# Local attention in eight slots per unit: projections one slot later, other turns, another order within a slot

### What does this kernel compute?

```python
h = shift_token(x)
q, k, v = split(h @ wqkv)                 # 128 -> 3 * 512
q, k = l2norm(q) * qs, l2norm(k) * ksc
q, k = rotary_xpos(q, k)
o = local_attention(q, k, v)              # windows of 64 look back one window
x = x + o @ wo
h = layernorm(shift_token(x)) * lg + lb
a, g = split(h @ w1 + b1)                 # 2 * 341
x = x + (a * gelu(g)) @ w2 + b2
```

### What was edited?

Projections of a unit go one slot later. Queries (part 0) and keys (part 1) are turned in slots 4 and 6 for the first tile (before: 3 and 5) and 6 and 10 for the second (before: 6 and 8), counted from the slot of the unit's turn_h. The item rstd_f goes one slot later. Within a slot, shift and turn_o come ahead of turn_p, out_o ahead of pv, and hidden ahead of all that is not ranked. No instruction is added, removed or resized.

```diff
@@ schedule_d
-        place(at + 15, ("shift", q), ("rstd_f", q))
+        place(at + 15, ("shift", q))
+        place(at + 16, ("rstd_f", q))
         place(at + 16, ("norm_f", q))
...
         place(at, ("turn_h", q))
         for t in range(TPS):
             for part in range(3):
-                place(at + 1 + 3 * t + part, ("project", q, t, part))
-            for part in range(2):
-                place(at + 3 + 3 * t + 2 * part, ("turn_qk", q, t, part))
-    rank = ('score', 'exp', 'turn_p', 'pv')
+                place(at + 2 + 3 * t + part, ("project", q, t, part))
+            for part, n in enumerate(((4, 6), (6, 10))[t]):
+                place(at + n, ("turn_qk", q, t, part))
+    rank = ('score', 'exp', 'shift', 'turn_o', 'turn_p', 'out_o', 'pv', 'hidden')
```

### What did one profiled run look like?

The page is one execution under the profiler, slowest core; times in us unless marked ns, Lnnn a source line. Parts: engine busy times, 40 slices in busy tenths (PEclk is TensorE's granted clock), DMA queues, the critical chain, the costliest instruction groups (busy, mean ns, idle before and its releaser), DMA issues. The chain is left out here.

```text
span 2234.3 us, 40732 instructions
## 1 busy us (share of the span) xinstructions
PE 1956.0 (88%) x9638; PEld 1244.9 (56%) x9638; DVE 1724.2 (77%) x4069; ACT 1644.0 (74%) x5239; POOL 1267.5 (57%) x2137
## 2 busy tenths in 40 slices
PE   4999999999999999999996794769976898988886
PEld 2555555555555555555554572346543666666665
DVE  4999999899899989999995435268875666666674
ACT  3888888888888888888884241479944788777874
POOL 2566776677677667676776432069865433443340
PEclk9999999999999999999998897779997999999999
DMA  1000000000000000000000501112220000000000
GB/s 45 1 1 4 12 9 4 3 17 4 5 11 10 4 3 17 4 4 12 8 1 4 167 24 42 31 38 104 95 98 13 1 1 1 1 1 1 1 1 20
DMA packets 30509, 45.93 MB, mean 21 GB/s; under 512 B 9352, under 2 KB 21904, under 8 KB 29952
## 3 DMA queue, kind: packets, MB, share of 16 engines
q1 hardware_dynamic: 29008, 40.52, 5.7%
q0 software_dynamic: 1248, 2.59, 0.3%
HBM read 39.34 MB, written 5.32 MB: 20 GB/s over the span
## 5 line engine op out<-in xcount | busy, mean ns | idle before, releaser
L405 ACT ACTIVATE a_prob<-a_scores,a_negmax 128x256 f32<-128x256 f32 x1536 | 704.9, 477 | 121.1 <-DVE a_negmax L506 98.4
L506 DVE TENSOR_REDUCE a_negmax<-a_scores 128x2 f32<-128x512 f32 x768 | 521.9, 680 | 59.6 <-PE a_scores L628 44.1
L628 PE MATMUL a_scores<-a_km,a_qT 32*128 32x512 f32 x1536 | 436.0, 646 | 18.0 <-issue 9.2
L639 PE MATMUL a_heads<-a_prob,a_diag 128*128 128x256 f32 x1536 | 397.4, 392 | 42.9 <-DVE a_acc L514 41.3
L639 PEld LDWEIGHTS a_heads<-a_prob,a_diag 128*128 128x128 f32 x1536 | 274.6, 191 | 187.7 <-issue 94.5
L308 POOL TENSOR_TENSOR a_diag<-ident,a_rowinv 128x256 f32<-128x256 f32 x384 | 244.2, 636 | 170.1 <-DVE a_rowinv L547 162.3
L405 ACT ACTIVATION_READ_ACCUMULATOR a_prob<-a_scores,a_negmax 128x1 f32 x1536 | 322.2, 210 | 0.0
L628 PEld LDWEIGHTS a_scores<-a_km,a_qT 32*128 32x128 f32 x1536 | 115.8, 184 | 142.9 <-issue 109.2
L1374 DVE TENSOR_TENSOR_SCAN c_state<-c_decay,c_psD 128x1024 f32<-128x1024 f32 x64 | 146.1, 2286 | 34.6 <-PE c_psD L1477 23.2
L1238 POOL TENSOR_TENSOR c_du<-c_state,c_c_row 128x1024 f32<-128x1024 f32 x64 | 151.2, 2365 | 34.0 <-DVE c_state L1374 24.7
L486 DVE SCALAR_TENSOR_TENSOR a_sums<-a_prob,a_rowinv,a_sums 128x256 f32<-128x256 f32 x288 | 137.6, 478 | 0.1
(11 more groups left out here) (286 smaller groups left out, 4202.1 us busy)
## 6 DMA issues: line engine op xcount, KB each, us to landing
c_c_row<-c_rows SPq DMA_DIRECT2D x32, 512.0 KB, 3.6
a_w<-in_a_w SPq DMA_DIRECT2D x12, 256.0 KB, 2.6
b_w<-in_b_w SPq DMA_DIRECT2D x1, 2816.0 KB, 14.7
a_rows<-in_a_rows SPq DMA_DIRECT2D x12, 128.0 KB, 2.0
b_w<-in_b_w SPq DMA_DIRECT2D x1, 1536.0 KB, 17.7
d_wqkv<-in_d_wqkv SPq DMA_DIRECT2D x2, 768.0 KB, 5.7
b_rows_in<-in_b_blank SPq DMA_DIRECT2D x1, 1518.0 KB, 8.8
b_packed<-b_rows_in SPq DMA_DIRECT2D x5, 264.0 KB, 4.2
```

Of the source, the lines that this page charges most:

```text
L405: ins = a.activation(prob[part % RING][:, c, :], psS[part % 2][:, c, :], ACT.Exp, bias=negmax[part % 2][:, c:c + 1], accum_out=rowsum[part ...
L506: v.tensor_reduce(negmax[part % 2][:, hs], psS[part % 2][:, hs, :], AX.X, ALU.max, negate=True).then_inc(s["negmax_ready"], 1)
L628: p.matmul(psS[part % 2][:, h * BH:(h + 1) * BH, :], qT[u][rows, t * P:(t + 1) * P], km[u][rows, c:c + BH, :], start=True, stop=True)\
L639: ins = p.matmul(psH[:, t, :], diag[part % RING][:, h, :], prob[part % RING][:, h * BH + 1, :], start=(j == 0 and h == 0), stop=(j == HG - ...
```

### What were the times without the change?

| what | value |
|---|---|
| median of 3 runs | 2242.54 us (2240.66 to 2250.02) |
| the profiled execution's own time | 2236.31 us |
| its span in the trace | 2234.3 us |
| last stage's start, from the busy tenths by slice | about 1700 us |
| 1965 to 1998 us: TensorE busy | 29.36 us of 33, granted clock 1.00 |
| the same, weight loads | 22.29 us |
| the same, VectorE, ScalarE, GpSimd busy | 22.43, 26.10, 13.97 us |

### Faster or slower?

New time over old: 0.9752, so faster.

The changed kernel takes 2189.37 us (median of 4 runs, 2186.22 to 2197.54) against 2241.68 us of the kernel before (median of 4 too). By the medians that is 52 us less, 2.3%; the ratio estimated from all the runs is 0.9752, with a 95% interval of 0.9728 to 0.9776.

The account below looks back on a forecast made before the run. TensorE was taken to bound the last stage; 2.4 us less waiting per unit over 15 units gave 36 us, less some 6 for ScalarE's fuller slot: 2212 us against 2242.54, range 2194 to 2236.

Parts of the forecast that it names:

- TensorE sets the pace: Last stage: in a stretch of 33 us TensorE is busy for 29.36, ScalarE 26.10, VectorE 22.43; TensorE's idle time can be won.
- The wait for the heads: Last stage, TensorE waiting for the normalised heads: the first projection's VectorE chain now follows the normalising, so 1.3 us per unit go.
- The wait for the key copies: Last stage, TensorE waiting for copies of turned keys: the second key turn gets a projection behind it, so 0.6 us per unit go.
- the wait for the psQ bank behind the hidden blocks: Last stage, TensorE waiting for a bank: a turn behind and a shorter VectorE chain ahead remove about 0.5 of 1.5 us per unit.
- ScalarE's fuller slot: Slot 6 of the last stage: key copies and a square between the GELUs and next exponentials give back some 6 us.
- The sum of 30 us: Whole kernel: 2.4 us per unit over 15 units of the steady part, 36 us, less some 6 us taken back.
- The strongest way to a slower kernel: Slot 7: 1.8 us more ScalarE work delays exponentials, the next unit's scores wait for their bank; net 1 us per unit, about 2258 us.

### Why the gain was forecast, and why it was too small

**The main cause of the 52 us.** Work was put where TensorE does not have to wait for it; nothing was removed. TensorE walks its list in order and is the pacing engine, and before it stood still 4.14 us in every unit of 32.30 us: 1.43 for the normalised heads, 1.94 for a psQ bank behind the hidden blocks (pieces of the feed-forward part's first product), 0.77 for the copies of turned, that is transposed, keys. After, 0.74 are left and a unit takes 28.90 us. That is 46.7 us in the middle of the stage, from the first to the last turn of heads; 9.4 us more come from the start ahead of it, and the end gives 1.7 back. It is the slots that do it: with the order within the slots put back the kernel took 2191.86 us, and the kernel before with the new order alone 2243.47 us, no different from before.

**TensorE sets the pace: right.** The forecast read this from 29.4 us of busy time in 33; in the changed kernel TensorE is busy for 32.3 of 33 us.

**The wait for the heads goes, because the first projection's chain on VectorE now follows the normalising: right.** With the projections alone put back in their old slots (2214.95 us) this wait came back, 1.0 us of idle time per unit; with the turns put back instead (2274.29 us) it stayed away. The forecast took it as 1.3 us from the idle time; from start to start it cost 1.43.

**The wait for the key copies goes, because a projection now stands behind the turn of the second tile's keys: right.** With this turn alone put back the wait came back, 0.6 us of idle time (0.77 from start to start), and the kernel took 2209.25 us.

**Of the wait for the psQ bank behind the hidden blocks about 0.5 us goes: this term was mis-sized.** 1.20 us went, from 1.94 to 0.74. The forecast gave two reasons: a projection with a shorter VectorE chain stands ahead of the hidden blocks, and a turn fills part of the wait. Neither move does much alone: 1.7 us were left with the projections later and the turns in their old slots, and 1.80 with the turns moved and the projections in their old slots. Only both together brought it to 0.74. What the forecast missed is that the turn of the first tile's keys, when it goes behind the hidden blocks, takes ScalarE's two key copies from ahead of the GELU that ends this wait (1939.41 and 1940.01 us before, with the GELU at 1944.14) to behind it (1929.23 and 1929.82 after, with the GELU at 1928.50). From the first hidden block to the GELU it is 2.43 us before and 1.76 after. This turn was not moved by itself, so its share is read from the traces and not measured.

**ScalarE's fuller slot gives 6 us back: wrong, nothing came back.** The key copies and a square did move between the GELUs and the next exponentials, but the scores' wait for their bank stayed at 0.2 us per unit, 2.0 us over 12 units after and 1.9 over 9 before. The forecast booked the move of the copies as a loss alone, while it is part of the gain at the bank. And it did not set against ScalarE's added 1.8 us what TensorE has more to do in the same two slots, a turn of 0.44 and a projection of 0.86 us; that this is why nothing came back is likely, but was not tried by itself.

**The sum of 30 us put the start of the stage at nothing.** It multiplied 2.4 us by 15 units and took 6 off. In the middle 3.40 us per unit went, 46.7 us together and 10.7 more than the 36 of the sum: the bank's share is the larger part, and the idle rows understate what the waits cost (3.3 against 4.14 us per unit). With the 6 us that were not given back, 9.4 us of the start, and 1.7 us lost at the end, the 30 become the 54.4 us that lie between the two profiled executions.

The start was not looked at. There TensorE waited 4.34 us for the first unit's keys of the first tile and, ten microseconds later, 4.35 us for those of the second tile. In the second wait its clock fell. The granted clock is the column behind GpSimd's busy time; 1.00 is 2.4 GHz and 0.50 is 1.2 GHz. The stretch with the wait before, and single microseconds of it and around it:

```profile
1700.60:1710.60 10.00, 5.07 (x14) 2.98 (x14) 1.87 (x6) 3.25 (x9) 4.03 (x3) 0.66 0.01 2
...
1699.00:1700.00 1.00, 1.00 (x6) 0.94 (x5) 0.86 (x2) 0.26 (x1) 0.59 (x1) 0.50 0.00 0
1702.00:1703.00 1.00, 0.00 (x0) 0.00 (x0) 0.00 (x0) 0.00 (x0) 1.00 (x1) 1.00 0.00 0
1704.00:1705.00 1.00, 0.03 (x1) 0.03 (x1) 0.00 (x0) 0.00 (x0) 0.91 (x1) 0.50 0.00 0
1712.00:1713.00 1.00, 1.00 (x2) 0.15 (x1) 0.85 (x2) 0.15 (x1) 0.61 (x1) 0.50 0.00 0
1714.00:1715.00 1.00, 1.00 (x9) 0.92 (x8) 0.84 (x2) 1.00 (x6) 0.00 (x0) 1.00 0.00 0
```

and the same place after, 20 to 30 us behind the stage's first matmul:

```profile
1716.20:1726.20 10.00, 7.25 (x38) 4.52 (x36) 5.63 (x15) 6.64 (x21) 5.30 (x4) 1.00 0.01 2
```

In both kernels the clock rises some 20 us behind the stage's first matmul. Before, TensorE then stands still for the keys, the clock falls while it does, and the work up to about 1713 us runs at the lower level. After, the clock stays up. These are the two waits before, and what stands in the second one's place after, where scores have come ahead of the turn:

```profile
1694.32 1.12 PE L2049 MATMUL d_psT<-ident,d_qk 128*128 128x128 f32 x4 [4.34 <-POOL d_qk L1777]
...
1704.97 1.12 PE L2049 MATMUL d_psT<-ident,d_qk 128*128 128x128 f32 x4 [4.35 <-POOL d_qk L1777]
```

```profile
1718.73 0.27 PE L2061 MATMUL d_psS<-d_mask,d_identb 128*128 128x256 bf16 x1 [1.82 <-ACT d_prob L1819]
...
1720.58 0.66 PE L2050 MATMUL d_psT<-ident,d_qk 128*128 128x128 f32 x4 [0.92 <-POOL d_qk L1778]
```

**The strongest way to a slower kernel was not the one that lay near.** The forecast named exponentials so late that the scores wait for their bank, which did not come. What the later projections do need is later turns: with the projections moved and the turns left in their old slots the kernel took 2274.29 us, 1.4% slower than before, since TensorE then waited for GpSimd's rotated keys (1.7 us) and queries (1.0 us) in every unit.

### What carries over to other kernels?

Where several engines walk one list, an item's slot has to leave its operands the time that their chain takes on the other engines, counted in the pacing engine's own work: by the ratios, the turns moved together with the projections that feed them gained 2.5%, the turns alone 1.3%, and the projections alone lost 1.4%. Size a wait from start to start of the pacing engine's items, not from its idle rows, and look at a stage's start by itself: here the clock fell in a wait there, and the work behind it ran at the lower level.

### What was not expected of the hardware?

The 9.4 us of the start are partly the clock's. A projection takes 1.71 us from start to start while the start runs at the lower level, 1.2 GHz (1710.84 to 1712.55 us after), and 0.86 us later, at 2.4 GHz. With the second tile's keys turned in their old slot the granted clock was 0.65 to 0.66 between 20 and 30 us behind the stage's first matmul, because it fell while TensorE waited there; with this turn two slots later it was 1.00. What the fall costs shows where this turn alone was moved (2224.13 us): the start has 120 matmuls on record as before, but TensorE is busy in it for 30.82 us instead of 34.80, and idle for 11.1 instead of 13.7. So of the 6.6 us that this turn takes off the start 2.6 are waiting, and 4.0 are the same work at a higher clock (0.85 instead of 0.76 on average). The Trainium skill says in "TensorE: Matmul & The Clock Gate", section "What's actually happening", that a gate sets TensorE's clock to half or full by how busy the engine has been of late; the traces agree, as the clock fell while TensorE stood still for 4.35 us and rose again after it had worked on.

It can happen in the steady part too. With the projections later and the turns in their old slots (2274.29 us), TensorE waits 1.74 us for the keys in every unit; in five units of the middle the clock fell behind this wait, and such a unit took 34.7 us instead of 33.6.
